# Twenty tile buffers instead of ten in the mixture-of-experts tail, and a new order of the last sequence's work

## The diff under test

The ring has twenty buffers; the ten new ones lie in the rest of the q and k stacks, in the idle half of the V buffer, and in three embedding and norm buffers that are no longer used. Tiles from number 21 on still wait for the scatter of the tile ten before them, now by an explicit wait. In the last sequence the remaining PV product is finished ahead of the first tile; tiles 2, 3 and 4 pass between the output projection and the gate logits; one more tile is scattered ahead of the four routing scatters (8 instead of 7); and the list of the later tiles is computed in four pieces with tile sums between them. In the other sequences the second Newton round of the norm moves from unit 8 to 13, the third from 13 to 17, and the norm is applied one unit later.

```diff
--- before.py
+++ after.py
     NA = (B - 1) * S // P - (E - 1)
-    RT = 10
+    RT = 20
     assert RT < NA and B % 2 == 0 and S == 512
...
         spare = [pair[0].rearrange("p h s -> p (h s)").bitcast(F32) for pair in stacks]
-        xin = [spare[u % 2][:, u // 2 * W:(u // 2 + 1) * W] for u in range(RT)]
+        xin = [spare[u % 2][:, u // 2 * W:(u // 2 + 1) * W] for u in range(HEADS * S // 2 // W * 2)]
+        xin += [vbuf[:, u * W:(u + 1) * W] for u in range(VN // W)]
+        xin += [rows.rearrange("p i d -> p (i d)")[:, 0:W] for rows in (emb[0], emb[1], xn)]
+        assert len(xin) == RT
         y = [row[:, D:2 * D] for row in xin]
...
         N_TA, N_TB = 17, 16
-        ROUTED_AFTER = 7
+        ROUTED_AFTER = 8
         N_INIT = 2
...
                     sp.wait_ge(y_out[u].sem, n // RT * 16)
+                if n >= NA:
+                    sp.wait_ge(y_out[(n - 10) % RT].sem, ((n - 10) // RT + 1) * 16)
                 sp.dma_start(xin[u], routed_rows[bass.ds(row, P), :]).then_inc(tile_in[u].sem, 16)
...
                             max_row(f, 0, M1)
-                        if 19 <= t < 19 + T and n.c < B:
-                            front_apply(n, t - 19)
+                        if 20 <= t < 20 + T and n.c < B:
+                            front_apply(n, t - 20)
                         if 32 <= t < 32 + T and not first:
...
                         attn_T(s.plus(1), 0)
-                    if t == 43 and last:
-                        tile_T(0)
                     if not first:
...
                 e = s.plus(1)
-                tile_T(1)
                 out_T(s, G - 1)
-                tile_T(2)
+                tile_T(0)
+                tile_T(1)
                 attn_T(e, 1)
-                for n in range(3, NT):
+                for n in range(2, NT):
                     tile_T(n)
...
                             products(f, 1, t // 9, misc((2, 4)[t // 9]))
-                        for piece in {0: (0, 1), 2: (2,), 3: (3,), 5: (4,), 7: (5, 6, 7), 8: (8,), 13: (9,),
-                                      17: (10,)}.get(t, ()):
+                        for piece in {0: (0, 1), 2: (2,), 3: (3,), 5: (4,), 7: (5, 6, 7), 13: (8,),
+                                      17: (9, 10)}.get(t, ()):
                             if n.c < B:
...
                 step(sig, nc.vector.tensor_tensor(per, per, done[:, :], ALU.subtract))
-                tile_ends(sig)
+
+            def later_tile_ends():
+                tile_ends(tb_step)
+
+            def later_tile_experts():
+                tile_experts(tb_step, NT - NA)
 
...
                 sig, n = tb_step, NT - NA
-                tile_experts(sig, n)
                 step(sig, nc.vector.scalar_tensor_tensor(out=shift[:, 0:E], in0=ends, scalar=float(-P),
...
                 e = s.plus(1)
-                tile_sum(0)
                 divide(s, G - 1, misc(5))
-                tile_sums(1, 3)
+                tile_sums(0, 2)
                 dve.wait_ge(emb_sum.sem, 2)
...
                 last_residual(s, 1)
+                tile_sum(2)
                 back_norm(s, 2)
                 back_norm(s, 3)
+                tile_sum(3)
                 last_logits(s)
                 choose(e)
-                tile_sum(3)
+                tile_sum(4)
                 for piece in range(4, 10):
...
                     if piece in (5, 7, 8):
-                        tile_sum({5: 4, 7: 5, 8: 6}[piece])
+                        tile_sum({5: 5, 7: 6, 8: 7}[piece])
                 positions(e, PVB)
...
                 back_norm(s, 11)
-                tile_sums(7, ROUTED_AFTER + 1)
+                tile_sum(8)
                 later_tile_counts()
-                tile_sums(ROUTED_AFTER + 1, ROUTED_AFTER + 3)
+                tile_sum(9)
+                later_tile_ends()
+                tile_sum(10)
+                later_tile_experts()
+                tile_sum(11)
                 later_tile_rows()
-                tile_sums(ROUTED_AFTER + 3, NT)
+                tile_sums(12, NT)
 
...
                         turn_xn(n, 1)
-                    if t == 43 and last:
-                        turn_tile(0)
 
...
                 pv(s, G - 1, 2)
-                turn_tile(1)
                 pv(s, G - 1, 3)
+                turn_tile(0)
+                pe.wait_ge(at_rdy.sem, at_rdy.at(s, 3))
+                turn_out(s, G - 1, misc(5))
                 pe.wait_ge(ta_step.sem, N_TA)
...
                 expert_tile(0)
-                turn_tile(2)
-                pe.wait_ge(at_rdy.sem, at_rdy.at(s, 3))
-                turn_out(s, G - 1, misc(5))
-                expert_tile(1)
+                turn_tile(1)
                 pe.wait_ge(at_rdy.sem, at_rdy.at(s, G))
                 turn_rows(attn, misc(7), 1, aT_ps)
-                turn_tile(3)
-                expert_tile(2)
+                expert_tile(1)
+                turn_tile(2)
                 pe.wait_ge(aT_rdy.sem, aT_rdy.at(s, C))
...
                     last_heads(tile, MB + tile // 2)
-                last_logits()
+                expert_tile(2)
+                turn_tile(3)
                 expert_tile(3)
                 turn_tile(4)
-                expert_tiles(4, 6)
+                last_logits()
+                expert_tile(4)
+                turn_tile(5)
+                expert_tiles(5, 6)
                 ranks(e, PVB)
```

More of the change, by code:

```diff
@@ L660, in end @@
                 e = s.plus(1)
+                out_T(s, G - 1)
+                tile_T(0)
                 tile_T(1)
-                out_T(s, G - 1)
-                tile_T(2)
                 attn_T(e, 1)
-                for n in range(3, NT):
+                for n in range(2, NT):
                     tile_T(n)
```

## What the kernel has to compute

```python
h = weight[x]                                        # (8, 512, 256)
h = h + attention(layernorm(h), W_qkv, W_o)          # RoPE, causal softmax
n = layernorm(h)
chosen = argmax(n @ gate_w.T)                        # one of 8
h = h + n + expert_w[chosen] @ n                     # the routed tile is n and h together
```

## Where the time went without the edit

| what | value |
|---|---|
| median of 3 runs | 579.81 us (578.75 to 583.91) |
| the profiled execution's own time | 578.54 us |
| its span | 576.8 us |
| TensorE matmul, busy | 514.7 us (89%) |
| VectorE, busy | 431.7 us (75%) |
| ScalarE, busy | 301.6 us (52%) |
| GpSimd, busy | 327.3 us (57%) |
| scatters to the output | 39, the last issued at 566.76 us |
| loads of tiles | 39, issued from 496.35 to 558.40 us |

### Profiler output for the unedited kernel

One profiled execution on the slowest core, in us unless ns is written; L12 is line 12 of the kernel. 1 busy time (PEld: TensorE's weight loads), 2 busy tenths in 40 slices (PEclk: granted clock), 3 DMA queues, 4 the chain that ended last, 5 costly groups with the idle time before them and its releaser, 6 DMA issues.

```text
span 576.8 us, 11717 instructions
## 1 busy us (share of the span) xinstructions
PE 514.7 (89%) x3540; PEld 281.2 (49%) x3540; DVE 431.7 (75%) x1175; ACT 301.6 (52%) x584; POOL 327.3 (57%) x533
## 2 busy tenths in 40 slices
PE   7827998998999899989998999999999998797881
PEld 3413444444654464446545554555455453385661
DVE  2687896688888888988898889787778779374220
ACT  0130457646674667476657665766667556421220
POOL 4600387647745775576557656725672525447672
PEclk9976989999999999999999999999999999998997
DMA  5034323302231223122312231223132347577980
GB/s 142 14 104 129 157 69 84 83 6 75 75 116 50 74 77 121 46 74 77 121 43 75 78 123 40 74 70 126 31 90 72 108 76 112 166 215 233 285 256 9
DMA packets 47979, 57.33 MB, mean 99 GB/s; under 512 B 8737, under 2 KB 38848, under 8 KB 47784
## 3 DMA queue, kind: packets, MB, share of 16 engines
q1 hardware_dynamic: 40366, 41.09, 27.1%
q0 software_dynamic: 5968, 14.05, 6.7%
q10 hardware_dynamic: 1584, 1.44, 0.8%
HBM read 18.78 MB, written 15.94 MB: 60 GB/s over the span
## 4 chain that ended last, share of the span: by engine, by line
PE 57%; DVE 11%; issue 8%; DMA 7%; ACT 5%; SPq 5%; POOL 4%; POOLq 0%; ACTq 0%; DVEq 0%
PE ps L1112 10%; PE ps L1187 10%; PE ps L1206 9%; PE ps L1169 8%; PE ps L1120 8%; SPq L299 4%; DVE negm L751 4%; PE ps L1448 3%; PE ps L1172 3%; ACT probs L569 3%; POOL qk L429 2%; PE ps L1103 2%; DVE qk L744 2%; PE ps L1149 2%; DMA qs<-routed_rows 2%
## 5 line engine op out<-in xcount | busy, mean ns | idle before, releaser
L751 DVE TENSOR_REDUCE negm<-ps 128x1 f32<-128x384 f32 (+3 forms) x352 | 216.0, 637 | 57.7 <-PE ps L1172 50.3
L569 ACT ACTIVATE probs<-ps 128x512 f32<-128x512 f32 (+1 forms) x352 | 189.6, 559 | 106.5 <-PE ps L1187 81.5
L443 POOL TENSOR_SCALAR_AFFINE_SELECT probs<-probs 128x128 f32<-128x128 f32 (+2 forms) x352 | 119.4, 347 | 177.0 <-ACT probs L569 168.9
L1169 PE MATMUL ps<-ks,qs 96*128 96x384 bf16 (+3 forms) x512 | 134.1, 308 | 5.8 <-DVE negm L751 5.7
L1187 PE MATMUL ps<-qs,ks 99*128 99x256 bf16 (+3 forms) x512 | 128.8, 303 | 9.8 <-ACT probs L569 9.3
L1206 PE MATMUL ps<-probs,vbuf 128*32 128x512 f32 (+3 forms) x1024 | 95.7, 446 | 1.3 <-POOL probs L443 1.3
L1187 PEld LDWEIGHTS ps<-qs,ks 99*128 99x128 bf16 x512 | 45.7, 98 | 78.8 <-ACT probs L569 41.5
L1172 PE MATMUL ps<-causal,idb 128*128 128x128 bf16 x384 | 82.8, 224 | 0.0
L1112 PE MATMUL ps<-xnT,wqk 128*128 128x512 f32 x128 | 68.6, 624 | 3.3 <-DVE qk L744 2.6
L1169 PEld LDWEIGHTS ps<-ks,qs 96*128 96x128 bf16 x512 | 48.3, 100 | 33.6 <-DVE negm L751 18.0
L523 ACT ACTIVATE xnT<-ps 128x256 f32<-128x256 f32 (+1 forms) x55 | 24.2, 446 | 75.0 <-PE ps L1435 48.6
(11 more groups left out here) (118 smaller groups left out, 631.0 us busy)
## 6 DMA issues: line engine op xcount, KB each, us to landing
qs<-parts SPq DMA_DIRECT2D x186, 64.0 KB
ks<-parts SPq DMA_DIRECT2D x176, 64.0 KB
qs<-routed_rows SPq DMA_DIRECT2D x20, 258.0 KB, 3.6
ks<-routed_rows SPq DMA_DIRECT2D x19, 258.0 KB, 3.4
routed_rows<-pad SPq DMA_DIRECT2D x9, 258.0 KB, 6.7
we<-in_w_exp SPq DMA_DIRECT2D x1, 2048.0 KB, 7.8
ks<-parts ACTq DMA_DIRECT2D x16, 64.0 KB
wqk<-in_w_qk SPq DMA_DIRECT2D x1, 512.0 KB, 3.9
```

Source lines behind the costliest of these rows:

```text
L443: nc.gpsimd.affine_select(out=v, in_=v, compare_op=ALU.is_ge, fill=zero, base=0, pattern=[[0, U2[k][2]], [1, P]], channel_multiplier=-1).t ...
L569: nc.scalar.activation(probs[:, n % RING, 0:w], ps[:, S2B + n % 2, 0:w], ACT.Exp, scale=HEAD_DIM ** -0.5).then_inc(exped.sem, 1)
L751: nc.vector.tensor_reduce(negm[:, g % 2, h0:h0 + n, i], ps[:, S1B + at % 3, 0:n * (i + 1) * P].rearrange("p (h w) -> p h w", h=n), AX.X, A ...
L1169: mm = pe.matmul(ps[:, bank, x_ * w:(x_ + 1) * w], q[0:TROWS, hd, i * P:(i + 1) * P], kk[0:TROWS, hd, 0:w], start=i > 0, stop=i == 0 and x ...
```

## A guess before measuring

The prediction took GpSimd's scatter issue, 1.27 us a tile, to pace the tail. It summed 3.3 + 1.3 + 0.5 - 1 to about 4 us of 579.8, giving 575.7 us, with a range of 571.5 to 579.3 us.

## Measured

Change in run time: -0.76%.

The changed kernel takes 576.42 us (median of 20 runs) where the kernel before, measured beside it, takes 580.53 us (20 runs). The ratio is 0.9924 with a 95% interval of 0.9903 to 0.9946: 4.4 us less, with an interval of 3.1 to 5.6 us. The ratio leaves out executions that fell into a slower state with a lower granted clock, while the medians, which are 4.1 us apart, are taken over all 20 runs. The profiled execution took 575.41 us, with a span of 573.6 us.

A forecast was written before the change was run, and what follows sets the result against it.

The forecast's parts named there:

- The pace is GpSimd's issue: In the tail, GpSimd's issue of scatters sets the pace, 1.27 us a tile.
- The holes of the short ring: In the tail, about 3.3 us lost to late tiles under the ring of ten; twenty buffers should close that hole.
- the wait for the scatter ten tiles back: From tile 21 on, a load's loop of 11 to 13 us against 12.7 us for ten scatters; 1 us given back.
- One scatter more ahead of the routing: Ahead of the routing scatters, eight scatters instead of seven fit in GpSimd's idle time, taking 1.3 us off the rest.
- The routing was to start up to 0.5 us earlier: Last sequence's routing scatters start at most 0.5 us earlier, as gate logits come no earlier than before.
- The way to the other side: 20 early loads fill the DMA queues during last routing; later tiles' list and loads start 5 us late, time 582 us.
- The moved Newton rounds: Newton rounds of the norm, moved to later units, were claimed to be worth nothing readable.

## Afterwards

### Why the prediction was right, and by which errors it came out so

The forecast was 575.7 us, about 4 us less; the change took the median from 580.53 to 576.42 us, a ratio of 0.9924 (0.9903 to 0.9946). The main cause is the one it named: in the tail GpSimd issues one indirect scatter every 1.28 us, and the change takes one issue and part of the gaps out of that chain. Ring and order without the moved Newton rounds gave 0.9933 (0.9905 to 0.9960), nearly all of it. The distance from the last sequence's first routing scatter to the last output scatter fell from 48.05 to 44.80 us, which is 3.25 us.

**The pace is GpSimd's issue, not the DMA queues.** This was read from the unbroken 1.28 us spacing. It is shown by the changed kernel with half the load traffic, in which each load of a tile brings half of every row: the DMA engines' share fell from 0.97 to 0.67 between 540 and 550 us, and the distance came down to 43.43 us, exactly 34 intervals, and stopped there. A tail paced by its traffic would have shortened much further. TensorE is the next limit, and it is near: where nothing held it in the kernel before, it began a tile every 1.15 us (three tiles in 3.44 us), 0.13 us less than the spacing of the scatters. So a faster issue alone could win about 0.13 us a tile, which is an estimate from these rows; no run tests it.

```profile
544.75 0.38 PE L1435 MATMUL ps<-idf,ks 128*128 128x128 f32 x2
...
548.19 0.38 PE L1435 MATMUL ps<-idf,qs 128*128 128x128 f32 x2
```

**The holes of the short ring were to give 3.3 us.** The direction is right, the size too large. Four kernels with ten buffers (the kernel before, the new order alone, the moved rounds alone, one round moved alone) lost 3.35, 2.1, 2.75 and 1.7 us in gaps, the time beyond 1.277 us an interval between the two marks; three with twenty (the ring alone, ring and order, the whole change) lost 1.2, 0.7 and 1.4 us. The means are 2.5 and 1.1 us, 1.4 us apart. The prediction took the holes of a single profile for a constant. It gave back 1 us for the wait for the scatter ten tiles back; 1.1 us of gaps are indeed left over, but no run leaves that wait out, so its share in them is not shown. The 2.3 us net stand against 1.4 us. The granted clock between 530 and 540 us (0.67 to 0.93 with ten buffers, 0.83 to 1.00 with twenty) is mixed into both means. With the twenty buffers alone the time measured 0.9987 (0.9953 to 1.0021), so this gain is read from the traces and is not clear in the times.

**One scatter more ahead of the routing was to give 1.3 us.** This holds: 35 issues instead of 36 follow, and with the new order of the last sequence alone the distance fell by this and by gaps that were 1.2 us shorter in that profile. That kernel measured 0.9965 (0.9932 to 0.9999).

**The routing was to start up to 0.5 us earlier.** This step failed. With the full clock in the stretch, the first routing scatter of the last sequence came 31.75 us behind that of the sequence before it in the kernel before, and 32.3 us behind it with the new order (32.34, 32.33 and 32.31 us in three kernels). Now two products and a turn of tiles (tiles 2 and 3, and the turn of tile 4) stand between the output projection and the gate logits, and the product of tile 4 behind them; the logits began 20.9 us behind that mark before (486.96 us) and 21.6 us after (485.17 us):

```profile
507.87 1.85 PE L1228 MATMUL ps<-wo,bT 128*128 128x8 f32 x16
```

```profile
506.72 1.89 PE L1240 MATMUL ps<-wo,bT 128*128 128x8 f32 x16
```

The 31.75 us are a single profile. The other three kernels with the old order took 32.7, 33.4 and 33.6 us, each with a granted clock of 0.66 to 0.96 between 500 and 510 us. In the changed kernel's own profile it is 33.7 us; there the granted clock fell to 0.92 between 500 and 510 us and four matmuls of a tile took 2.05 us in place of 1.13 us. So at the full clock the new order pays 0.6 us for its scatter.

**The way to the other side**, a list and loads of the later tiles 5 us late behind full DMA queues, did not come. The DMA engines' share from 510 to 520 us rose from 0.63 to 0.91, but the first load of a later tile was issued at 531.38 us where it had been 534.01 us.

**The moved Newton rounds were held to be worth nothing readable.** This is the step that was wrong. Each of three middle sequences, from about 150 to about 320 us, became 0.31 us shorter (170.58 to 169.66 us for the three), and profiles that share the edit or lack it alike agree within 0.03 us; the step ahead of them, from about 92 to about 149 us, took 56.99 us in the kernel before and 56.69 us with the moved rounds. Four times 0.3 us is 1.2 us for the kernel. In the sequence behind them the profiles of one and the same program differ by over 1 us at the full clock, and no gain can be read there. Alone, the moved rounds measured 0.9962 (0.9925 to 0.9998), an interval that holds 1.2 us and much else. The prediction gave no reason for putting them at nothing; what it left out is what stands behind the rounds. In the kernel before, the last operation of the round at unit 8, on 4 elements a partition, took 2.13 us in place of 0.16 us, from 73.24 us, while GpSimd ran a subtraction of 2.14 us from 73.21 us; the next maximum, which TensorE waits for, stood behind it. The Trainium skill, "GPSIMD Engine Reference", section "Key points", says that GpSimd shares its SBUF interfaces with VectorE and contends with VectorE instructions that have two SBUF inputs. This trace agrees: the operation has two such inputs, and it ended when GpSimd's did, at about 75.4 us.

In the first sequence this collision has a price that repeats. The stretch that holds it, between two writes of the row maxima (69.88 to 86.21 us in the kernel before), takes 16.2 to 16.5 us in the four kernels with the round at unit 8 and 15.0 us in the four without, and the granted clock from 80 to 85 us is 0.66 to 0.77 in the ones and 1.00 in the others. In two of those without, the clock then fell between 85 and 95 us (to 0.59 and 0.58 at the lowest), and the win was gone.

The collision alone does not account for the steady gain, though. The moved rounds meet GpSimd again: the operation behind the last of them is held for 2.07 us in the middle sequences, and TensorE then waits 1.2 us a sequence for the attention rows. With only the round at unit 8 moved, to unit 13, no operation of the norm is held so long, and the gain is smaller, 0.2 us of the 0.31 us a sequence. Four such gains are 0.8 us, and the measured time does not show them: its ratio is 1.0026 (0.9999 to 1.0053), so how much of a steady gain in the profiles reaches the median is not settled. Nor do TensorE's waits explain the gain. For three sequences they went from 2.4 us for the maxima and 3.1 us for the exponentials to 3.6 us for the attention rows and 1.4 us for the exponentials, 0.5 us less where 0.9 us were won; with the one round moved they stayed at 5.5 us where 0.6 us were won. By which path the moved rounds shorten a middle sequence stays open.

**Where the rest of the lead at 485 us came from.** In the profiles the changed kernel is 1.8 us ahead at the first routing scatter of the last sequence but one (485.17 against 486.96 us). The changed kernel and the one with half the load traffic are the same program up to the tail. Their first sequence, from about 55 to about 92 us, took 35.9 and 38.5 us, with granted clocks of 1.00 and 0.66 between 55 and 60 us, and 1.00 and 0.59 between 85 and 90 us. The 2.6 us between them go with the clock and belong to no edit. The profiles say where such time goes, and only the ratio of many runs says what the change is worth.

The sum by what the profiles show is 1.4 us from the ring's gaps, 1.3 us from the scatter moved ahead, 0.6 us lost on a later routing and 1.2 us from the Newton rounds, together 3.3 us; the measured 4.4 us have an interval of 3.1 to 5.6 us, and the sum lies at its lower end. The prediction overrated the ring by 0.9 us and the start of the routing by 1.1 us and missed the 1.2 us of the Newton rounds, so that its 4.1 us came out near the measurement in part by luck. What stays open is where the 1.1 us between the sum and the measurement belong (the stretch of the first sequence is a candidate that no run isolates), why a given run loses the clock at the start or near 500 us, and how much of the spread of the single edits' ratios is that.

### What to carry to other kernels

When one engine issues at a fixed spacing without a gap, count its issues between two marks and multiply: the product is the floor, the remainder is the most that buffers can give back, and only issues moved ahead of the first mark lower the floor itself. A move of tiny operations is not free of effect: look for a 4-element operation that lasts as long as the large one of the engine beside it, and ask what stands behind it and what will stand behind it at its new place. Compare steps that repeat from profile to profile (here three middle sequences, to 0.03 us) before crediting an edit with a lead that one profile shows, and check that they do repeat: the start and the sequence behind the middle ones differed by over 1 us between profiles of one program.

### What the runs showed of the hardware that was not expected

- A VectorE operation on 128 by 4 elements took 2.13 us instead of 0.16 us while GpSimd ran a two-input operation of 2.14 us, and ended with it; the same pair (2.08 and 2.13 us) stands at 129 us.
- Halving the bytes of each tile load (258 to 130 KB) brought the median landing from 3.6 to 2.3 us, and the spacing of the output scatters stayed at 1.28 us.
- Two profiles of the same instructions differ by 2.6 us in the stretch from about 55 to about 92 us (38.5 and 35.9 us), with a granted clock of 0.66 against 1.00 in the 5 us from 55 us.
- Taking away one held operation of 2.13 us went with a granted clock of 1.00 instead of 0.66 to 0.77 in the 5 us from 80 us, in all four profiles without it against all four with it.
